# A four-layer graph network on one core: the score term and the tanh of the relational layer change places

## The chip, the cores and the metric

The kernel runs on one core of a Trainium2 chip. The metric is the device time of one execution in microseconds (us); the median of three runs is quoted. Engines are named TensorE (PE in the profile, its weight loads PEld), VectorE (DVE), ScalarE (ACT), GpSimd (POOL) and SyncE (SP). Each has its own stream of instructions, executed in order; a wait stands in that stream, so whatever is behind it waits too. Engines meet only over semaphores.

## The reference

A table of 12,500 nodes with 32 features goes through four graph layers, each ahead of which it is normalised, and each of which adds to it. There are 200,000 edges, sorted by their target node. What matters here is the second layer:

```python
x = h[src]
y = h[dst]
c = w_comp[etype]                                   # 86 relations x 16 bases
xb = jnp.einsum('ei,bio->ebo', x, weight)           # 16 products of 32 features for each edge
msg = jnp.einsum('eb,ebo->eo', c, xb)
x_hat = x @ A1_w.T + A1_b
y_hat = y @ A2_w.T + A2_b + rel_emb[etype]
a = jnp.tanh(jax.nn.relu(jnp.sum(x_hat * y_hat, axis=-1) / scale))
nei = jax.ops.segment_sum(a[:, None] * msg, dst, num_segments=N)
```

The other three layers are a gather of source rows, a simple function of each, and a sum by target node.

## The kernel before

Nodes lie in 98 blocks of 128. Edges are cut into steps of 128, one edge per partition; four steps are a *lot* (HB = 4), two lots a *pair*, and a turn of the relational layer's loop (`body1` on each engine) takes four lots, two pairs. There are 104 turns (NARROW), the last written outside the loop.

For the relational layer the products of each node with all 16 bases, and x_hat, are worked out once for each node and written to a table in memory, 544 numbers of four bytes a row (ROW1). So in the loop, for each lot:

- GpSimd gathers the rows of the four steps, one indirect DMA for a step (L511, 128 rows of 2176 bytes), into `g1` (part of `arena`). It waits for `row_used[k]` first: the buffer has room for one turn, and the product that reads a lot's rows last frees them for the same lot of the next turn.
- SyncE broadcasts the four steps' target and relation numbers to all partitions (L433, 256 KB), once ScalarE's selector of that lot (`sel_ready`) has freed the buffer.
- ScalarE makes from them the distances (L722) and from these the 0/1 selectors (L729, L731); it also makes the one-hot matrices of the target nodes (L743, L750). It copies the selected terms out of PSUM into `yc` (`copy_yc`, L710), copies the next indices (L582), and takes the tanh of the scores (`attention`, L716).
- TensorE selects relation coefficients and target terms with the selectors (`edge_terms`, L1375 and L1377, into one PSUM bank, which L710 frees), and adds the messages to the nodes (`scatter1`, L1269, 16 matmuls for a pair).
- VectorE, for a pair: the coefficients (L1131, needs the tanh), two products of gathered rows with coefficients (`products`, L1138, even lot into `arena`, odd lot into `tT`), and two reductions over the 16 bases (`messages`, L1144). For the pair that comes next it also makes the score: the product x_hat * y_hat (`score_terms`, L1116, waits for both lots' gathers and for `yc`) and its sum (`score_sum`, L1121).

In the order of the program the pair that comes next has its score made in the pair before it. ScalarE works ahead too: in the step of lot k it makes the selectors of four lots on, copies the terms of three lots on, and, where k is odd, takes the tanh of the pair that begins one lot on. The order is written out by hand; no scheduler changes it.

Of the kernel before, what the change touches and what calls it, by code (L numbers as in the profile page):

```python
# [82 lines left out]
def gnn(nc, x_in, src, dst, edge_attr, etype, weight, W0, b0, eps0, W1, wcomp, wself, A1, A1b, A2, A2b,  # L83
# [11 lines left out]
    with ctx:  # L95
# [139 lines left out]
        def after(i, k, n, end):  # L235

            return None if end and k + n >= LOTS else (i + (k + n) // LOTS, (k + n) % LOTS)
# [307 lines left out]
        def _(act):  # L545
# [88 lines left out]
            def next_lot(i, k, end):  # L634

                act.wait_ge(gathered1[k], i * 64 + 64)
                if not end:
                    narrow_lot(i + 1, k)
# [68 lines left out]
            def copy_yc(i, k):  # L707
                act.wait_ge(yc_done[k], i + 2)
                act.wait_ge(coef_ready[k // 2], i + 1)
                nc.scalar.copy(yc[:, k], ps7).then_inc(yc_copied, 1)  # L710

            def attention(i, p):

                act.wait_ge(score_ready[p], i + 1)
                w = slice(2 * p * HB, (2 * p + 2) * HB)
                nc.scalar.activation(att[:, w], score[:, w], ACT.Tanh, scale=float(D) ** -0.5).then_inc(att_ready[p], 1)  # L716

            def selector_distances(i, k):

                act.wait_ge(steps_loaded[k], i * 16 + 16)  # L720
                act.wait_ge(sel_ready[(k - 1) % LOTS], i + (1 if k == 0 else 2))
                nc.scalar.activation(off[:, :, :, :], rowb[:, k], ACT.Abs, scale=-1.0, bias=part[:, 0:1]  # L722
                                     ).then_inc(off_ready[k], 1)

            def selectors(i, k):

                act.wait_ge(off_ready[k], i + 1)
                act.wait_ge(yc_done[k], i + 1)
                nc.scalar.activation(nodeT[:, k], off[:, :, 0, :], ACT.Relu, scale=-1.0, bias=ones[:, 0:1]  # L729
                                     ).then_inc(node_sel_ready[k], 1)  # L730
                nc.scalar.activation(relT[:, k], off[:, :, 1, :], ACT.Relu, scale=-1.0, bias=ones[:, 0:1]  # L731
                                     ).then_inc(sel_ready[k], 1)

            def body1(i, end):
                for k in range(LOTS):
                    ahead = [after(i, k, n, end) for n in range(5)]
                    if k == 0:
                        next_lot(i, 0, end)
                    if k + 1 < LOTS:
                        next_lot(i, k + 1, end)  # L740

                    for u in range(HB):
                        last = nc.scalar.activation(away[:, u, :], iota[:, :], ACT.Abs, scale=-1.0,  # L743
                                                    bias=tabs[:, DLOC, bass.ds(i * BODY + (k * HB + u), 1)])
                    last.then_inc(away_ready[k], 1)
                    if ahead[4]:
                        selector_distances(*ahead[4])
                    act.wait_ge(away_ready[k], i + 1)
                    act.wait_ge(mm_done[k], i + 1)
                    nc.scalar.activation(onehot[:, k], away[:, :, :], ACT.Relu, scale=-1.0, bias=ones[:, 0:1]  # L750
                                         ).then_inc(onehot_ready[k], 1)
                    if ahead[4]:
                        selectors(*ahead[4])
                    if ahead[3]:
                        copy_yc(*ahead[3])
                    if k % 2 == 1 and ahead[1]:
                        attention(ahead[1][0], ahead[1][1] // 2)
                    act.wait_ge(onehot_ready[k], i + 1)

            for b in range(BANKS):  # L760
# [7 lines left out]
            with act.Fori(0, NARROW - 1) as i:  # L768
                body1(i, False)
            body1(NARROW - 1, True)  # L770
            norm(2, 0)
            lots(2)
# [6 lines left out]
        def _(dve):  # L779
# [329 lines left out]
            def score_terms(i, p, first=False):  # L1109

                for k in (2 * p, 2 * p + 1):
                    dve.wait_ge(gathered1[k], i * 64 + 64)
                dve.wait_ge(yc_copied, i * LOTS + (2 * p + 3))
                if not first:
                    dve.wait_ge(score_ready[1 - p], i + p)
                tt(yprod[:, :, :], pair(p, g1)[:, :, MSG:ROW1], pair(p, yc)[:, :, BASES:YC], ALU.mult  # L1116
                   ).then_inc(yprod_ready[p], 1)

            def score_sum(i, p):
                dve.wait_ge(yprod_ready[p], i + 1)  # L1120
                nc.vector.reduce_sum(score[:, 2 * p * HB:(2 * p + 2) * HB], yprod[:, :, :], AX.X  # L1121
                                     ).then_inc(score_ready[p], 1)

            def coefficients(i, p):


                dve.wait_ge(att_ready[p], i + 1)
                for k in (2 * p, 2 * p + 1):
                    dve.wait_ge(mm_done[k], i + 1)
                w = slice(2 * p * HB, (2 * p + 2) * HB)  # L1130
                nc.vector.scalar_tensor_tensor(pair(p, coef), att[:, w].unsqueeze(2).to_broadcast([P, 2 * HB, BASES]),  # L1131
                                               0.0, pair(p, yc)[:, :, 0:BASES], ALU.max, ALU.mult
                                               ).then_inc(coef_ready[p], 1)

            def products(i, k):

                dve.wait_ge(msg_ready[(k - 2) % LOTS], i + (1 if k < 2 else 2))
                tt(prods[k % 2][:, :, :, :], g1[:, k, :, 0:MSG].rearrange("p u (o b) -> p u o b", o=D),  # L1138
                   coef[:, k].unsqueeze(2).to_broadcast([P, HB, D, BASES]), ALU.mult).then_inc(row_used[k], 1)

            def messages(i, k):
                dve.wait_ge(row_used[k], i + 2)
                dve.wait_ge(mm_done[k], i + 1)
                nc.vector.reduce_sum(msg[:, k], prods[k % 2][:, :, :, :], AX.X).then_inc(msg_ready[k], 1)  # L1144

            def body1(i, end):
                for k in (0, 2):
                    ahead = after(i, k, 2, end)
                    if ahead:
                        ahead = (ahead[0], ahead[1] // 2)  # L1150
                    coefficients(i, k // 2)
                    dve.wait_ge(coef_ready[k // 2], i + 2)
                    products(i, k)
                    products(i, k + 1)
                    messages(i, k)
                    if ahead:
                        score_terms(*ahead)
                        score_sum(*ahead)
                    messages(i, k + 1)

            score_terms(0, 0, first=True)
            score_sum(0, 0)
            with dve.Fori(0, NARROW - 1) as i:
                body1(i, False)
            body1(NARROW - 1, True)
            scattered(1)
            step(cp(iota_ps, iota[:, :]))
# [276 lines left out]
```

## Time and profile before

| | |
|---|---|
| runs | 8497.6, 8505.08, 8513.25 us, median 8505.08 |
| profiled execution | 8497.6 us, span 8495.7 us |
| busy over the span | PE 55%, DVE 52%, ACT 26%, POOL 73% |
| granted TensorE clock over the span | 0.51 of full speed |
| DMA | 726.39 MB, mean 86 GB/s |

The busy shares are means over four layers with different limits. In three of the layers GpSimd issues small gathers and the other engines wait a good part of the time; in the relational layer, which lies between some 2250 and 4420 us of the span, VectorE, ScalarE and the DMA engines are far busier than in the mean, so that layer has to be read by itself. "Idle before" in a row is the time that the engine stood still ahead of an instruction, and the name behind the arrow is what ended it. Matmuls are pipelined, so their busy time overlaps.

### The profile page before, as it was taken

Reading aid. Unit: us, or ns where it says so; the run is one execution under the profiler, and the core shown is the slowest. Engines: PE = TensorE matmul, PEld = TensorE weight load, DVE = VectorE, ACT = ScalarE, POOL = GpSimd, SP = SyncE. Lnnn points to the kernel's source line nnn. Section 1 sums busy time; section 2 is a strip of 40 time slices with the busy share of each in tenths; the row PEclk is TensorE's granted clock in tenths of the full one; section 3 lists DMA queues with packets and bytes.
Section 4 is the critical chain, followed back from the end, with each engine's and each line's share of the span. In section 5 each row is a group of like instructions: output and inputs, shape, how many; then the busy total and the mean of one; then the engine's idle time right before and its main releaser. Section 6 shows DMA issues by size and latency. Waiting matters only on the chain. (4 is left out here: it accounts for less than half of the span.)

```text
span 8495.7 us, 104883 instructions
## 1 busy us (share of the span) xinstructions
PE 4664.6 (55%) x23835; PEld 4122.1 (49%) x23836; DVE 4391.3 (52%) x8833; ACT 2228.0 (26%) x5812; POOL 6214.1 (73%) x6577
## 2 busy tenths in 40 slices
PE   4555555555777777777874444444445444444444
PEld 3444444444577777777763333333333333333333
DVE  6555555555699999999982222222223222222222
ACT  1000000001688888888860000000000000000000
POOL 6777777775777777777757777777775777777776
PEclk6555555555655555555555555555555555555555
DMA  4111111111788888888860000000000000000001
GB/s 85 26 26 26 26 26 26 26 26 39 252 263 264 262 264 263 264 263 262 266 202 13 13 13 13 13 13 13 13 13 18 13 13 13 13 13 13 13 13 19
DMA packets 599594, 726.39 MB, mean 86 GB/s; under 512 B 339548, under 2 KB 433308, under 8 KB 596385
## 3 DMA queue, kind: packets, MB, share of 16 engines
q0 software_dynamic: 290064, 544.60, 24.3%
q1 hardware_dynamic: 309497, 181.39, 7.7%
q8 instruction: 16, 0.26, 0.0%
q14 instruction: 17, 0.14, 0.0%
HBM read 685.53 MB, written 40.64 MB: 85 GB/s over the span
## 5 line engine op out<-in xcount | busy, mean ns | idle before, releaser
L511 POOL DMA_INDIRECT lanes<-table,idx x4764 | 4513.6, 947 | 1548.1 <-issue 1451.0
L1277 PE MATMUL ps<-arena 128*128 128x128 f32 x9528 | 2718.7, 458 | 3219.0 <-DVE arena L1005 2331.4
L1277 PEld LDWEIGHTS ps<-arena 128*128 128x128 f32 x9528 | 2268.4, 328 | 3631.0 <-issue 3556.1
L1005 DVE TENSOR_TENSOR arena<-lanes,ps 128x512 f32<-128x512 f32 x794 | 546.0, 688 | 2853.0 <-DMA lanes<-table,idx 2853.0
L511 POOL DMA_INDIRECT arena<-table,idx x1664 | 1580.9, 950 | 595.6 <-issue 514.6
L586 ACT COPY idx<-tabs 128x4 int32 (+1 forms) x1191 | 228.2, 193 | 5718.8 <-DMA lanes<-table,idx 5714.0
L992 DVE TENSOR_TENSOR arena<-ps,node 128x512 f32<-128x512 f32 (+1 forms) x1588 | 1048.0, 680 | 0.0
L1377 PE MATMUL ps<-t,arena 128*128 x3328 | 955.2, 402 | 0.0
L1377 PEld LDWEIGHTS ps<-t,arena 128*128 128x128 f32 x3328 | 860.2, 318 | 0.0
L1269 PE MATMUL ps<-lanes 128*128 128x32 f32 x3328 | 752.2, 402 | 123.8 <-issue 113.5
L1269 PEld LDWEIGHTS ps<-lanes 128*128 128x128 f32 x3328 | 725.4, 330 | 150.5 <-issue 150.5
L1375 PEld LDWEIGHTS ps<-relparts,arena 128*128 128x128 bf16 x4992 | 593.9, 171 | 365.5 <-ACT arena L710 354.4
L1375 PE MATMUL ps<-relparts,arena 128*128 128x48 bf16 x4992 | 510.4, 219 | 337.8 <-ACT arena L710 337.8
L1020 DVE TENSOR_TENSOR lanes<-lanes 128x128 f32<-128x128 f32 x397 | 119.5, 301 | 976.4 <-DMA lanes<-table,idx 963.9
L743 ACT ACTIVATE arena<-iota,tabs 128x128 f32<-128x128 f32 x1664 | 531.7, 391 | 0.0
L1138 DVE TENSOR_TENSOR arena<-arena,ps 128x2048 f32<-128x2048 f32 x208 | 475.6, 2286 | 7.1
L1138 DVE TENSOR_TENSOR tT<-arena,ps 128x2048 f32<-128x2048 f32 x208 | 474.2, 2280 | 0.0
L1144 DVE TENSOR_REDUCE lanes<-arena 128x128 f32<-128x2048 f32 x208 | 473.8, 2278 | 0.0
L1144 DVE TENSOR_REDUCE lanes<-tT 128x128 f32<-128x2048 f32 x208 | 473.3, 2275 | 0.0
L722 ACT ACTIVATE arena<-arena,part 128x1024 f32<-128x1024 bf16 x416 | 472.0, 1135 | 0.3
L1030 DVE SCALAR_TENSOR_TENSOR arena<-lanes,ps 128x128 f32<-128x128 f32 x1588 | 344.4, 277 | 0.0
L1280 PE MATMUL ps<-lastrow,arena 128*128 128x8 bf16 x1588 | 339.9, 214 | 0.0
(201 smaller groups left out, 2887.0 us busy)
## 6 DMA issues: line engine op xcount, KB each, us to landing
arena<-step_rows SPq DMA_DIRECT2D x416, 256.0 KB, 4.7
lanes<-table,idx POOLq DMA_INDIRECT x4764, 2.4
arena<-table,idx POOLq DMA_INDIRECT x1664, 4.4
table<-arena SPq DMA_DIRECT2D x24, 1088.0 KB
lanes<-in_edge_attr SPq DMA_DIRECT2D x384, 64.0 KB
table<-h SPq DMA_DIRECT2D x18, 256.0 KB, 2.4
edge_rows<-arena SPq DMA_DIRECT2D x1, 2496.0 KB, 8.4
lanes<-self_loop_table,selfi POOLq DMA_INDIRECT x98, 2.4
```

Source lines behind the costliest of these rows:

```text
L511: pool.indirect_dma_start(out=into, out_offset=None, in_=tableD[l], in_offset=bass.IndirectOffsetOnAxis(ap=index, axis=0)).then_inc(there, 16)
L722: nc.scalar.activation(off[:, :, :, :], rowb[:, k], ACT.Abs, scale=-1.0, bias=part[:, 0:1]).then_inc(off_ready[k], 1)
L743: last = nc.scalar.activation(away[:, u, :], iota[:, :], ACT.Abs, scale=-1.0, bias=tabs[:, DLOC, bass.ds(i * BODY + (k * HB + u), 1)])
L992: tt(to[:, k], iota_ps.unsqueeze(1).to_broadcast([P, HB, P]), node[:, bass.ds(i * ROUND + (EXN + k * HB), HB)].unsqueeze(2).to_broadcast([ ...
L1005: tt(wmsg[:, k], rows_[:, k].unsqueeze(2).to_broadcast([P, HB, WB, D]), factors[:, k].unsqueeze(3).to_broadcast([P, HB, WB, D]), ALU.mult) ...
L1030: last = nc.vector.scalar_tensor_tensor(wmsg[:, k, u], total[:, k % LOTS, u].unsqueeze(1).to_broadcast([P, WB, D]), 0.0, mask[:, k, u].uns ...
L1138: tt(prods[k % 2][:, :, :, :], g1[:, k, :, 0:MSG].rearrange("p u (o b) -> p u o b", o=D), coef[:, k].unsqueeze(2).to_broadcast([P, HB, D, ...
L1144: nc.vector.reduce_sum(msg[:, k], prods[k % 2][:, :, :, :], AX.X).then_inc(msg_ready[k], 1)
L1269: last = mm(ps[:, bass.ds(w[u], D)], onehot[:, k, u, :], msg[:, k, u], start=False, stop=True, skip_group_check=True)
L1277: last = mm(ps[:, bass.ds(w[u], WB * D)], onehotw[:, k, u, :], wmsg[:, k, u].rearrange("p w f -> p (w f)"), start=False, stop=True, skip_g ...
L1375: mm(ps7[:, u, :], relT[:, k, u, :], relparts[:, part_, :], start=(part_ == 0), stop=False, skip_group_check=True)
L1377: last = mm(ps7[:, u, BASES:YC], nodeT[:, k, u, :], yf[:, bass.ds(w[u], D)], start=False, stop=True, skip_group_check=True)
```

## The change

Two places are written in another order; nothing is added or removed. On ScalarE `attention` (odd lots) stands ahead of `copy_yc`. On VectorE the score term and the score sum of the next pair stand ahead of the even lot's `messages`, where they stood between the two.

```diff
@@ -751,10 +751,10 @@
                     if ahead[4]:
                         selectors(*ahead[4])
+                    if k % 2 == 1 and ahead[1]:
+                        attention(ahead[1][0], ahead[1][1] // 2)
                     if ahead[3]:
                         copy_yc(*ahead[3])
-                    if k % 2 == 1 and ahead[1]:
-                        attention(ahead[1][0], ahead[1][1] // 2)
                     act.wait_ge(onehot_ready[k], i + 1)
@@ -1152,10 +1152,10 @@
                     products(i, k)
                     products(i, k + 1)
-                    messages(i, k)
                     if ahead:
                         score_terms(*ahead)
                         score_sum(*ahead)
+                    messages(i, k)
                     messages(i, k + 1)
```

On VectorE, the first pair of a turn in the loop's body, with the semaphores that each instruction waits for (`gathered1_3` and `gathered1_2` are the gathers of the next pair's two lots, `scatter_done` the scatter matmuls of a lot, `gathered_used` the name of `row_used`):

```order
 L1138 TENSOR_TENSOR arena<-arena,ps 128x2048 [waits msg_ready_2,coef_ready_0]
 L1138 TENSOR_TENSOR tT<-arena,ps 128x2048 [waits msg_ready_3]
-L1144 TENSOR_REDUCE lanes<-arena 128x128 [waits scatter_done_0,gathered_used_0]
 L1112 ISA
 L1113 ISA [waits gathered1_3,gathered1_2]
 L1116 TENSOR_TENSOR arena<-arena 128x256 [waits score_ready_0,yc_copied]
 L1121 TENSOR_REDUCE arena<-arena 128x8 [waits yprod_ready_1]
+L1144 TENSOR_REDUCE lanes<-arena 128x128 [waits scatter_done_0,gathered_used_0]
 L1144 TENSOR_REDUCE lanes<-tT 128x128 [waits scatter_done_1,gathered_used_1]
 L1131 SCALAR_TENSOR_TENSOR ps<-arena 128x128 [waits scatter_done_3,scatter_done_2,attention_ready_1]
```

The reduction of the even lot moved from ahead of the wait for the gathers to behind the sum; the reduction of the odd lot and the coefficients stand where they stood.

On ScalarE, the end of an odd lot's step and the beginning of the even lot's after it, before:

```order
L729 ACTIVATE arena<-arena,ones 128x512
L731 ACTIVATE arena<-arena,ones 128x512
L710 COPY arena<-ps 128x192
L716 ACTIVATE arena<-arena 128x8
L582 ISA
L582 COPY idx<-tabs 128x4
```

and now:

```order
L729 ACTIVATE arena<-arena,ones 128x512
L731 ACTIVATE arena<-arena,ones 128x512
L716 ACTIVATE arena<-arena 128x8
L710 COPY arena<-ps 128x192
L582 ISA
L582 COPY idx<-tabs 128x4
```

The tanh (L716) and the copy out of PSUM (L710) changed places; the selectors ahead of them and the copy of the indices behind them did not move.

## Rows read from the trace of the kernel before

**Rows 1.** Busy time by stretch, the narrow loop: us, then each engine's.
```profile
core 0: us, PE busy (x) PEld busy (x) DVE busy (x) ACT busy (x) POOL busy (x), PEclk, DMA share, GB/s
2252.00:4414.00 2162.00, 1706.70 (x11543) 1652.72 (x11543) 2050.80 (x1451) 1865.52 (x4347) 1565.54 (x1648) 0.50 0.85 262
```

**Rows 2.** Instances of line L1138, whole span: duration in ns, starts in us.
```profile
L1138 DVE TENSOR_TENSOR arena<-arena,ps x208: 2286/2286/2289, 2252.2 to 4412.0; 128x2048 f32<-128x2048 f32 x104
```

**Rows 3.** Timeline of VectorE, 3004 to 3028 us: start, duration, engine, line, [idle before].
```profile
3004.35 2.29 DVE L1138 TENSOR_TENSOR arena<-arena,ps 128x2048 f32<-128x2048 f32 x1
3006.55 2.28 DVE L1138 TENSOR_TENSOR tT<-arena,ps 128x2048 f32<-128x2048 f32 x1
3008.75 2.28 DVE L1144 TENSOR_REDUCE lanes<-arena 128x128 f32<-128x2048 f32 x1
3011.30 0.42 DVE L1116 TENSOR_TENSOR arena<-arena 128x256 f32<-128x256 f32 x1 [0.27 <-DMA arena<-table,idx]
...
3012.09 2.27 DVE L1144 TENSOR_REDUCE lanes<-tT 128x128 f32<-128x2048 f32 x1
3014.28 0.29 DVE L1131 SCALAR_TENSOR_TENSOR ps<-arena 128x128 f32<-128x128 f32 x1
3014.61 2.29 DVE L1138 TENSOR_TENSOR arena<-arena,ps 128x2048 f32<-128x2048 f32 x1
...
3021.60 0.43 DVE L1116 TENSOR_TENSOR arena<-arena 128x256 f32<-128x256 f32 x1 [0.31 <-DMA arena<-table,idx]
...
3024.92 2.29 DVE L1138 TENSOR_TENSOR arena<-arena,ps 128x2048 f32<-128x2048 f32 x1
```

**Rows 4.** Timeline of GpSimd, 3005.5 to 3018 us.
```profile
3007.41 0.94 POOL L511 DMA_INDIRECT arena<-table,idx  x1 [0.55 <-issue]
3008.66 0.95 POOL L511 DMA_INDIRECT arena<-table,idx  x1 [0.30 <-issue]
...
3016.16 0.95 POOL L511 DMA_INDIRECT arena<-table,idx  x1 [0.30 <-issue]
3017.68 0.94 POOL L511 DMA_INDIRECT arena<-table,idx  x1 [0.56 <-issue]
```

**Rows 5.** Waits, 2400 to 3800 us: us in total, times, longest us.
```profile
POOL arena L511 <- issue: 331.5, 1012, 2.1
...
DVE arena L1116 <- DMA arena<-table,idx: 60.4, 75, 1.9
POOL arena L511 <- DVE arena L1138: 49.9, 58, 1.3
```

**Rows 6.** DMA issues of GpSimd, 3016 to 3017 us: the median us to landing is last.
```profile
arena<-table,idx POOLq DMA_INDIRECT x1, 5.2
```

**Rows 7.** Instances of tile arena on GpSimd, 2400 to 3800 us.
```profile
L511 POOL DMA_INDIRECT arena<-table,idx x1073: 940/946/1167, 2399.3 to 3799.2; - x179
...
DMA to landing us min/median/max: 3.6/4.4/5.9
```

**Rows 8.** Timeline of SyncE, 3015 to 3018 us.
```profile
3016.80 0.33 SPq L433 DMA_DIRECT2D arena<-step_rows  x1
```

**Rows 9.** DMA issues of GpSimd, 3014.8 to 3015 us.
```profile
arena<-table,idx POOLq DMA_INDIRECT x1, 3.6
```

**Rows 10.** Timeline of ScalarE, 3005.5 to 3018 us.
```profile
3011.11 0.30 ACT L710 COPY arena<-ps 128x192 f32<-128x192 f32 x1
3012.21 0.21 ACT L716 ACTIVATE arena<-arena 128x8 f32<-128x8 f32 x1 [0.80 <-DVE arena L1121]
...
3015.92 0.71 ACT L731 ACTIVATE arena<-arena,ones 128x512 bf16<-128x512 f32 x1
3016.54 0.29 ACT L710 COPY arena<-ps 128x192 f32<-128x192 f32 x1
```

**Rows 11.** Timeline of TensorE, 3009 to 3013.5 us.
```profile
3009.85 3.62 PE L1269 MATMUL ps<-lanes 128*128 128x32 f32 x16 [0.31 <-issue]
3013.28 0.31 PE L1375 MATMUL ps<-relparts,arena 128*128 128x48 bf16 x3
```

## The prediction, made before the changed kernel was run

> **What bounds the kernel now.** Only the relational layer is touched, so its stretch of the trace is what I read. First the table of stretches [rows 1]: in the 2162 us that the narrow loop takes, VectorE is busy for 2050.8 us (95%), TensorE 79%, ScalarE 86%, GpSimd 72%, the DMA engines 85%. Next the instances of the product line, L1138 [rows 2]: 208 of each form, the first starting at 2252.2 and the last at 4412.0. A turn of the loop serves two pairs of lots, so 207 pair steps fill 2159.8 us: 10.43 us for a pair, 20.87 us for a turn.
>
> Then VectorE's timeline [rows 3]. One pair step reads: product (lot even) 3004.35, product (odd) 3006.55, reduction of the even lot 3008.75, the score term L1116 at 3011.30 after 0.27 us idle that a gather ended, and the next pair's first product at 3014.61. Instructions that follow without a wait start 2.20 us apart (3006.55 to 3008.75), though each lasts 2.28. Without its wait L1116 would have started at 3010.95, so the step's own work is 10.26 - 0.35 = 9.91 us, and VectorE alone would turn in 19.8 us, not 20.87.
>
> GpSimd's timeline [rows 4] says where the rest comes from. A pair's eight gathers start 1.25 us apart, and the first of them (3007.41) starts 0.77 us after the pair's even product ended (3004.35 + 2.29 = 3006.64); the next burst likewise: 3017.68 against 3014.61 + 2.29 = 3016.90, 0.78. That product is the last reader of the rows of the buffer, so it starts the burst for the same lots of the next turn. The last gather of the burst starts at 3016.16, 8.75 us after the first, and L1116 of that pair starts at 3021.60 [rows 3], 5.44 us later, again with an idle time that a gather ended. Its first product starts at 3024.92 and ends at 3027.21, 5.61 us after L1116's start. That closes a ring of waits over one turn:
>
> product ends, 0.77 to the first gather, 8.75 to the last gather's start, 5.44 until it has landed and L1116 starts, 5.61 to the end of the next product of this pair: 20.57 us.
>
> The mean turn is 20.87, so this ring sets the time, with 0.30 us for the turns in which GpSimd halts inside a burst (its longest idle time is 2.1 us) and for pairs that run outside the ring. The waits agree [rows 5]: in 1400 us, about 134 pair steps, L1116 waited 75 times for a gather, GpSimd 58 times for the even product. A pair that lands early waits for nothing; its neighbour pays.
>
> **The change, part by part.** *VectorE.* No instruction is added or removed. L1116 and the sum L1121 of the next pair, which stood behind the even lot's reduction L1144, now stand ahead of it; this is so in both halves of the body, so 206 times and in the one step outside the loop. The even reduction has no wait of its own to hide (its two semaphores come from a product that is done and from a scatter of the turn before) and nobody waits for it early. But L1116 waits for the eight gathers, and behind it on VectorE now stand two reductions instead of one. What was ahead of the wait, covering 2.2 us of the gathers' flight, now comes after it. In the ring, the stretch from L1116's start to the end of the product grows by that one reduction: 5.61 + 2.19 = 7.80 us (2.19 is the spacing from 3012.09 to 3014.28 of the other reduction in [rows 3]). The product still releases the gathers, so nothing of the burst starts earlier relative to it. The new ring is 0.77 + 8.75 + X + 7.80 = 17.32 + X, where X is the time from the last gather's start to L1116's start.
>
> *What X becomes.* Before it was 5.44, of which 5.2 is the landing [rows 6] and 0.26 the rest (3021.60 - 3016.16 - 5.18). Over 1073 gathers the landing is 3.6 at least, 4.4 in the median and 5.9 at most [rows 7]. The long ones are those beside a broadcast of step rows: the gather at 3016.16 starts 0.64 us ahead of the broadcast issued at 3016.80 [rows 8] and took 5.2; the one at 3014.91, 1.9 us ahead of it, took 3.6 [rows 9]. So the phase decides. The broadcast is issued 0.2 us after selector L731 on ScalarE, and ScalarE runs from the score on: sum, tanh L716 at 3012.21, then the distances and selectors up to L731 at 3015.92, ended 3016.63 [rows 10]; the broadcast is thus 4.6 us behind L716. Take the start of the even reduction before (3008.75) as the zero of a step, where both products are out. The last gather starts at +7.41. Afterwards L1116 starts at w, with w the new wait, L716 at w + 0.9, the broadcast 4.6 + 0.2 later (0.2 for the copy L710 that now stands behind L716): w + 5.7. With a turn near 22.7, w = 11.35 - 9.91 = 1.4, and the broadcast goes out at +7.1, 0.3 us ahead of the last gather. That is still beside it, so I keep a long landing, a little under today's 5.2 since the traffic per us falls by 8%: 5.0, X = 5.26.
>
> Turn: 17.32 + 5.26 = 22.58, and 0.2 of the 0.30 for GpSimd's halts, which fall into the ring as before: 22.78 us. That is 1.91 us more than 20.87, over 103 turns 197 us. The lower end: landing 3.6 each time gives 17.32 + 3.86 + 0.2 = 21.38, +53 us; the upper end, 5.9 each time, 23.68, +289 us. The median landing, 4.4, gives 22.18, +135 us.
>
> *ScalarE.* The tanh L716 now stands ahead of the copy L710 (the looked-up terms out of PSUM). Alone this is worth nothing: the coefficients L1131 at 3014.28 come 1.9 us after the tanh has ended (3012.21 + 0.21), covered by a reduction, and afterwards by two. What it can cost: L710 frees the PSUM bank for the next selection matmuls, and now waits for the score as well. TensorE is in its 16 scatter matmuls from 3009.85 to 3013.47, +1.1 to +4.7 of the step [rows 11], and the next selection matmuls stand behind them. The copy would end at w + 0.9 + 0.15 + 0.3 = +2.8, 1.9 us before that cover is gone. The other copy, the one that the next L1116 needs, ends at +7.4 or so, and that L1116 comes at 11.35 + 1.4 = +12.7: 5 us to spare. I cost this edit at nothing from both sides, and the queue of SP follows L731 as worked out above. Nor is the tanh a new wait: scatter results that L1131 also needs are there at +4.7 plus a hand-over, and L1131 comes at 1.4 + 0.8 + 4.4 = +6.6.
>
> **Sum.** The profiled execution took 8497.6 us (span 8495.7). 8497.6 + 197 = 8695; the median of the three runs lies 7.5 us above it, so 8702, which I round to **8700 us**.
>
> **The rivals.**
> *The busiest engine sets the time.* VectorE is busy 95% of the stretch and its work is the same: 9.91 us a pair whatever the order, so the kernel stays at 8505. For it: the share. Against it: 20.87 is 1.05 us over VectorE's work, and L1116's idle time is ended by gathers in 75 of some 134 steps [rows 5]. The Trainium skill (Perfetto Trace Analysis, Identifying the Most-Contended Engine) has the engine of the highest occupancy as the one to judge by; by that alone this change is worth zero. Chance 4%.
>
> *Not slower: the gathers land so much earlier that the ring opens.* With fewer bytes per us and bursts that no longer touch, the landing shrinks. The point from which it decides is exact: 17.32 + X falls under 20.87 when X is under 3.55, a landing of 3.3 or less. If it got to 2.6, the ring would be 20.2 us, under what GpSimd needs for 16 gathers (20.0 and the handshakes, 20.6): 0.27 us a turn gained, 28 us, 8477. Against it: of 1073 landings none was under 3.6 [rows 7]. The Trainium skill (DMA: Bandwidth & Descriptors, Anatomy of one DMA — SWDGE path) puts such a transfer at 2.0 us plus its bytes over 436 GB/s, an estimate of 2.6 us for the 278,528 bytes of a gather; here no landing comes near it, so the trace does not bear it out under this load. Chance 4%.
>
> *Slower, but by less: the broadcast slips out of the last gather's way.* If ScalarE is 1 us later or earlier than I place it, the landing is 3.6 to 4.0 instead of 5.0; at 3.8 the turn is 21.58, +0.71, 73 us: 8578. For it: the early landings of today are real [rows 9]. Against it: w itself grows with the landing, which pulls the broadcast back beside the gather. Chance 10%.
>
> *Slower by more: ScalarE or TensorE joins the ring*, because the copy behind the tanh holds the selection matmuls. It decides once the copy ends later than +4.7, that is from w = 3.3 on, and each us beyond costs a us a pair, at 0.5 us 103 us more: 8800. Chance 4%.
>
> **How the numbers follow.** Forecast 78%, its own range 8620 to 8770 (landing 4.2 to 5.7). I widen the low end to 8600 for a part of the third case and leave the rest outside. A change under 0.2%, 17 us, can't be told from none. Slower 0.92 (forecast, third and fourth case), same 0.05, faster 0.03.
>
> **What would show it.** Right: L1138's 207 steps take about 11.4 us each; L1116 idle some 1.4 us in nearly every step, ended by a gather; the first gather still 0.77 us behind the even product; GpSimd's longer idle time before each burst (1.3 us and more); VectorE's busy share of the loop down to 87%; the other layers unchanged. Wrong: landings under 3.6, L1116 ended by L710, or an idle time in front of L1131 or L1144.

## The result, and the profile after

The changed kernel takes 8662.46 us (median of five runs, 8660.35 to 8673.08) against 8505.08 before (8496.61 to 8513.8): a ratio of 1.0192, 95% interval 1.0181 to 1.0203. It is slower by 157 us of the medians. The profiled execution took 8675.0 us with a span of 8673.2, 177.5 above the span before.

The stretches of the changed kernel, in the columns of [rows 1]: the narrow loop first, then, from a second view, what lies ahead of it and behind it.

```profile
2253.00:4579.00 2326.00, 1706.66 (x11543) 1652.57 (x11543) 2056.26 (x1452) 1871.55 (x4347) 1566.14 (x1648) 0.50 0.81 243
...
0.00:2253.00 2253.00, 1233.88 (x5704) 1008.33 (x5706) 1162.58 (x4511) 187.85 (x636) 1656.20 (x1753) 0.53 0.22 46
4579.00:8673.00 4094.00, 1734.21 (x6590) 1466.89 (x6590) 1176.77 (x2872) 174.78 (x831) 3002.00 (x3176) 0.50 0.09 14
```

The loop grew from 2162 to 2326 us, 164 us, with the same instructions and, to within 0.3%, the same busy time of VectorE; its share fell from 95% to 88%. The granted TensorE clock is 0.50 in both. The stretch behind the loop holds the same instructions and is 4094 us against 4081 (4414 to 8495 us before): the profiled execution is 12.5 us above its own median, and I take that part as scatter between runs, since nothing in it was changed. Line L1138 in the columns of [rows 2]:

```profile
L1138 DVE TENSOR_TENSOR arena<-arena,ps x208: 2286/2286/2290, 2253.3 to 4576.7; 128x2048 f32<-128x2048 f32 x104
```

207 pair steps in 2323.4 us are 11.22 us each, 22.45 us a turn against 20.87. VectorE's timeline, as [rows 3]:

```profile
3005.64 2.29 DVE L1138 TENSOR_TENSOR arena<-arena,ps 128x2048 f32<-128x2048 f32 x1
3007.85 2.28 DVE L1138 TENSOR_TENSOR tT<-arena,ps 128x2048 f32<-128x2048 f32 x1
3011.76 0.43 DVE L1116 TENSOR_TENSOR arena<-arena 128x256 f32<-128x256 f32 x1 [1.63 <-DMA arena<-table,idx]
3012.22 0.42 DVE L1121 TENSOR_REDUCE arena<-arena 128x8 f32<-128x256 f32 x1
3012.55 2.27 DVE L1144 TENSOR_REDUCE lanes<-arena 128x128 f32<-128x2048 f32 x1
3014.75 2.27 DVE L1144 TENSOR_REDUCE lanes<-tT 128x128 f32<-128x2048 f32 x1
3016.94 0.29 DVE L1131 SCALAR_TENSOR_TENSOR ps<-arena 128x128 f32<-128x128 f32 x1
3017.26 2.29 DVE L1138 TENSOR_TENSOR arena<-arena,ps 128x2048 f32<-128x2048 f32 x1
```

and GpSimd's, as [rows 4]:

```profile
3008.71 0.95 POOL L511 DMA_INDIRECT arena<-table,idx  x1 [0.81 <-DVE arena L1138]
...
3017.47 0.95 POOL L511 DMA_INDIRECT arena<-table,idx  x1 [0.30 <-issue]
3020.33 0.95 POOL L511 DMA_INDIRECT arena<-table,idx  x1 [1.91 <-DVE arena L1138]
```

Both reductions now stand behind the wait: from L1116's start (3011.76) to the end of the next even product (3017.26 + 2.29 = 3019.55) it is 7.79 us, where it was 5.61. The first gather still starts 0.78 us behind the even product (3005.64 + 2.29 = 3007.93, then 3008.71; and 3019.55, then 3020.33). So GpSimd, which went from burst to burst with 0.5 us between, stands idle for 0.8 and 1.9 us here. The waits, as [rows 5], over 2600 to 3800 us (107 pair steps):

```profile
POOL arena L511 <- DVE arena L1138: 140.8, 93, 2.6
DVE arena L1116 <- DMA arena<-table,idx: 133.1, 103, 2.8
```

L1116 waits for a gather in 103 of 107 steps, 1.29 us on the mean each time, and GpSimd waits for the even product ahead of 93 bursts. Neither L1131 nor L1144 waits for anything.

### The profile page after: what moved, and what is told of

Its sections match the earlier page's. It is cut to its first block and busy times, and to the rows that moved or that the text cites. A ratio compares the mean times of both kernels' runs of the same rounds, so it can differ in the third digit from the quotient of the medians.

```text
span 8673.2 us, 104883 instructions
## 1 busy us (share of the span) xinstructions
PE 4674.7 (54%) x23835; PEld 4127.8 (48%) x23836; DVE 4395.6 (51%) x8833; ACT 2234.2 (26%) x5812; POOL 6224.3 (72%) x6577
## 5 line engine op out<-in xcount | busy, mean ns | idle before, releaser
L1138 DVE TENSOR_TENSOR arena<-arena,ps 128x2048 f32<-128x2048 f32 x208 | 475.6, 2286 | 7.1
L1138 DVE TENSOR_TENSOR tT<-arena,ps 128x2048 f32<-128x2048 f32 x208 | 474.1, 2279 | 0.0
L1144 DVE TENSOR_REDUCE lanes<-tT 128x128 f32<-128x2048 f32 x208 | 473.3, 2275 | 0.0
L1144 DVE TENSOR_REDUCE lanes<-arena 128x128 f32<-128x2048 f32 x208 | 473.3, 2275 | 0.0
```

## The experiments

All start from the kernel before or the changed one and keep every computation. The kernel before was run again beside each set, and the ratios are to it.

**One half of the change at a time.** The first has only VectorE's half:

```diff
                     products(i, k + 1)
-                    messages(i, k)
                     if ahead:
                         score_terms(*ahead)
                         score_sum(*ahead)
+                    messages(i, k)
                     messages(i, k + 1)
```

> Only VectorE's half of the change: the score ahead of the even reduction, ScalarE's order as before. Ring of waits (even product ends, gathers, score, two reductions, next even product): the whole change is this half, so 8655 to 8680 us as with both halves, L1116 idle some 1.2 us in every pair step. Rival (the tanh ahead of the copy out of PSUM costs or gives part of it): more than 10 us away from that, below it if the copy behind the tanh held TensorE, above it if the tanh's earlier place helped.

Measured: 8657.17 us, ratio 1.0195 (1.0178 to 1.0212), against 1.0192 for the whole change. The second has only ScalarE's half:

```diff
+                    if k % 2 == 1 and ahead[1]:
+                        attention(ahead[1][0], ahead[1][1] // 2)
                     if ahead[3]:
                         copy_yc(*ahead[3])
-                    if k % 2 == 1 and ahead[1]:
-                        attention(ahead[1][0], ahead[1][1] // 2)
```

> Only ScalarE's half of the change: the tanh ahead of the copy out of PSUM, VectorE's order as before. Ring of waits: neither stands in the ring, so 8490 to 8515 us, the same as before; the most that could move is the phase of the broadcasts by 0.2 us. Rival (the copy is held by the score and TensorE's selection matmuls come late): 20 us and more above before, with L1116 or L1131 idle until ScalarE or TensorE.

Measured: 8498.74 us, ratio 1.0006 (0.9997 to 1.0016), no difference that can be told. The loss is VectorE's half.

**More behind the wait, and less.** If the ring of waits is right, the time must follow what stands between L1116 and the end of the next even product, in both directions. One kernel puts the score ahead of the odd product:

```diff
                     products(i, k)
-                    products(i, k + 1)
-                    messages(i, k)
                     if ahead:
                         score_terms(*ahead)
                         score_sum(*ahead)
+                    products(i, k + 1)
+                    messages(i, k)
                     messages(i, k + 1)
```

> The score ahead of the odd product, so that one product and both reductions stand behind the wait. Ring of waits: 2.2 us more in the ring than in the changed kernel, and the odd lot's gathers start up to 0.5 us late because its product now stands behind the wait: 24.7 to 25.3 us a turn against 22.5, so 8890 to 8960 us. Rival (the time lost does not grow with what stands behind the wait, for instance because landings shorten with the lower load or the loss is a fixed cost of the wait): 8660 to 8760 us.

Measured: 8999.6 us, ratio 1.0600 (1.0582 to 1.0618). The rival that the loss doesn't grow is out; but it grew by 40 us more than the highest that I had given. VectorE's timeline of this kernel:

```profile
3010.53 0.43 DVE L1116 TENSOR_TENSOR arena<-arena 128x256 f32<-128x256 f32 x1 [2.43 <-DMA arena<-table,idx]
3010.99 0.42 DVE L1121 TENSOR_REDUCE arena<-arena 128x8 f32<-128x256 f32 x1
3011.33 2.28 DVE L1138 TENSOR_TENSOR tT<-arena,ps 128x2048 f32<-128x2048 f32 x1
3013.53 2.28 DVE L1144 TENSOR_REDUCE lanes<-arena 128x128 f32<-128x2048 f32 x1
3015.72 2.28 DVE L1144 TENSOR_REDUCE lanes<-tT 128x128 f32<-128x2048 f32 x1
3018.38 0.30 DVE L1131 SCALAR_TENSOR_TENSOR ps<-arena 128x128 f32<-128x128 f32 x1 [0.38 <-PE ps L1269]
3018.72 2.29 DVE L1138 TENSOR_TENSOR arena<-arena,ps 128x2048 f32<-128x2048 f32 x1
```

From L1116 to the product's end it is now 10.48 us (3018.72 + 2.29 - 3010.53), 0.5 more than the product and two reductions account for: L1131 waits for TensorE's scatter, in 206 of 208 steps, because `scatter_pair` waits for the odd product (`row_used`), and that product is now late too. In a turn this comes once into the ring. The burst itself is longer as well, 9.34 us on the mean for 8.92 in the changed kernel, as the odd lot's gathers wait for the late odd product. The turn is 25.71 us.

The other kernel puts the score behind both reductions:

```diff
                     messages(i, k)
+                    messages(i, k + 1)
                     if ahead:
                         score_terms(*ahead)
                         score_sum(*ahead)
-                    messages(i, k + 1)
```

> The score of the next pair behind both reductions (before: between them; in the change: ahead of both). Ring of waits: the score's start to the end of the next even product shrinks by a further 2.19 us to 3.4 us, the ring to 0.8 + 8.9 + 5.4 + 3.4 = 18.5 us and it no longer binds; L1116 waits for no gather. What binds then is VectorE's own 19.8 us plus the tanh, which nothing covers any more: 0.4 to 0.5 us idle ahead of L1131 in each pair, so 20.7 to 21.1 us a turn, 8485 to 8530 us in all. Rival (VectorE's order as such costs, whatever stands behind the wait; or the gathers set a rate of their own): L1116 still waits for a gather in most steps and the time is 8500 or above with no idle time ahead of L1131.

Measured: 8532.44 us, ratio 1.0050 (1.0033 to 1.0066), just over the range I gave; the turn is 21.18 us. As expected L1116 waits for no gather at all. What holds VectorE instead, over 2600 to 3800 us:

```profile
DVE ps L1131 <- PE ps L1269: 51.2, 57, 0.9
...
DVE ps L1131 <- ACT arena L716: 15.7, 57, 0.3
```

The tanh, now uncovered, costs 0.28 us in every second pair, and in the others L1131 waits 0.9 us for the scatter. The part that I had left out is, as I read the timeline, a chain through three engines: a later score makes a later tanh, and behind the tanh ScalarE makes selectors and the copy L710, TensorE's selection matmuls wait for that copy, and the scatter stands behind them on TensorE:

```profile
3006.90 0.30 ACT L710 COPY arena<-ps 128x192 f32<-128x192 f32 x1
3007.26 0.30 PE L1375 MATMUL ps<-relparts,arena 128*128 128x48 bf16 x3 [1.71 <-ACT arena L710]
3009.49 3.60 PE L1269 MATMUL ps<-lanes 128*128 128x32 f32 x16
...
3013.50 0.21 ACT L716 ACTIVATE arena<-arena 128x8 f32<-128x8 f32 x1 [2.04 <-DVE arena L1121]
...
3013.74 0.30 DVE L1131 SCALAR_TENSOR_TENSOR ps<-arena 128x128 f32<-128x128 f32 x1 [0.28 <-ACT arena L716]
...
3017.70 0.71 ACT L731 ACTIVATE arena<-arena,ones 128x512 bf16<-128x512 f32 x1
3018.32 0.29 ACT L710 COPY arena<-ps 128x192 f32<-128x192 f32 x1
3018.67 0.30 PE L1375 MATMUL ps<-relparts,arena 128*128 128x48 bf16 x3 [3.34 <-ACT arena L710]
3020.90 3.60 PE L1269 MATMUL ps<-lanes 128*128 128x32 f32 x16
...
3024.64 0.34 DVE L1131 SCALAR_TENSOR_TENSOR ps<-arena 128x128 f32<-128x128 f32 x1 [0.90 <-PE ps L1269]
```

In the first pair the copy lets the selection start at 3007.26, the scatter runs from 3009.49 to 3013.09, and the coefficients of that pair (3013.74) wait for the tanh (3013.50) alone. Behind that tanh come the selectors (the last, L731, at 3017.70) and then the copy at 3018.32. In the next pair the selection starts at 3018.67, the scatter runs from 3020.90 to 3024.50, and L1131 at 3024.64 has waited for it. So the score can be too early for the gathers and too late for the scatter.

**Between the two.** The odd reduction is cut by steps and the score put into the cut, so that the second part covers the tanh. `messages` is given the range of steps; its first part has the waits, its last one tells TensorE:

```diff
                     messages(i, k)
+                    messages(i, k + 1, slice(0, 2))
                     if ahead:
                         score_terms(*ahead)
                         score_sum(*ahead)
-                    messages(i, k + 1)
+                    messages(i, k + 1, slice(2, HB))
```

> The odd lot's reduction is cut in two halves of two steps each; the score of the next pair stands between the halves, 1.1 us later than before, and the second half (1.1 us) covers the tanh. Ring of waits: 20.9 - 1.1 = 19.8 us with the halts of GpSimd, which no longer binds; what is left is GpSimd's 16 gathers (20.04 us and 0.2 of halts) and VectorE's 19.9 us: 20.2 to 20.5 us a turn, 8430 to 8470 us. Rival (the last experiment's other wait, scatter ahead of the coefficients, comes with every us by which the score is later): L1131 idle until TensorE in most pairs and 8490 us or more.

Measured: 8435.65 us, ratio 0.9933 (0.9916 to 0.9949). With three steps ahead of the score and one behind:

> As with the halves, but three of the odd reduction's four steps stand ahead of the score and one (0.55 us) behind it. Ring of waits: further open, 19.2 us; it can't gain any more, since GpSimd binds at 20.2. If the score's lateness brings the wait for the scatter, as with the score behind both reductions (8532 us), it shows here in part: L1131 idle 0.2 to 0.5 us until TensorE in every second pair, 8450 to 8500 us, above the version with halves. Rival (only the uncovered tanh cost time there): the same as with halves.

Measured: 8469.03 us, ratio 0.9977 (0.9967 to 0.9986). The waits over 2600 to 3800 us, first with halves, then with three steps and one (TensorE's lines are 4 numbers on, L1273 is the scatter):

```profile
POOL arena L511 <- DVE arena L1138: 14.9, 49, 0.3
...
DVE arena L1116 <- DMA arena<-table,idx: 9.1, 13, 1.3
```

```profile
DVE ps L1131 <- PE ps L1273: 32.9, 54, 0.6
...
DVE arena L1116 <- DMA arena<-table,idx: 4.6, 6, 1.4
```

With halves neither wait is left to speak of: 0.08 us a pair for the gathers, none for the scatter, and the turn is 20.31 us (2 x (4350.1 - 2248.0) / 207, from line L1138's first and last start). With the score another 0.55 us later the wait for the scatter is there, in every second pair and up to 0.6 us, and about two thirds of the gain are gone (19 us left of 52). So the halves gained as I had expected. With three steps and one the tanh is still covered, no wait for it is in the view, and time is lost all the same; so in the kernel with the score last the uncovered tanh was not all that cost time.

**What makes a landing long.** The prediction's other term was X, from the last gather's start to L1116. In these two kernels SyncE holds back the broadcast for the even lots until ScalarE has made the next lot's distances, some 2.6 us more; all else is the changed kernel (first) or the kernel before (second). The broadcast of the odd lots still follows, now 1.8 us behind that of the even lots where it was some 4.3.

```diff
+            def step_rows(i, k, late):
+                sp.wait_ge(sel_ready[k], i + 1)
+                if late and k % 2 == 0:
+                    sp.wait_ge(off_ready[k + 1], i)
+                sp.dma_start(...)                       # as before
+            for k in range(LOTS):
+                step_rows(0, k, False)
-            with sp.Fori(0, NARROW) as i:
+            with sp.Fori(1, NARROW) as i:
                 for k in range(LOTS):
-                    sp.wait_ge(sel_ready[k], i + 1)
-                    sp.dma_start(...)
+                    step_rows(i, k, True)
```

> The changed kernel, but the broadcast of the even lots' step rows waits some 2.6 us longer, until ScalarE has made the next lot's distances; it is issued 2 us or more behind the last gather of a burst instead of 0.5 us ahead of it. If the broadcast beside the last gather makes its landing long, the time from its start to L1116 falls from 4.95 to 4.1 to 4.4 us and the turn by as much: 8570 to 8610 us. Rival (a landing is long from the gathers' own traffic): 4.9 us as before and 8650 to 8680 us.

Measured: 8571.24 us, ratio 1.0093 (1.0076 to 1.0110).

> The kernel before with the same later broadcast. If the broadcast makes the landing long: last gather's start to L1116 falls from 5.4 to 4.4 or less where it binds, the ring to 19.6 us, and GpSimd's own 16 gathers bind: 20.2 to 20.5 us a turn, 8430 to 8470 us, faster than before. Rival (the gathers' own traffic): 8490 to 8515 us.

Measured: 8418.04 us, ratio 0.9912 (0.9895 to 0.9928), the fastest of all so far, and a little better than the range that I gave; the kernel before took 8487.87 beside it, 17 us less than in the first runs.

One burst of the changed kernel with the late broadcast (its lines are 7 numbers on, L1123 is L1116, L518 the gather, L434 the broadcast): its last gather, the broadcast, the score.

```profile
3018.48 0.95 POOL L518 DMA_INDIRECT arena<-table,idx  x1 [0.31 <-issue]
...
3020.79 0.33 SPq L434 DMA_DIRECT2D arena<-step_rows  x1
...
3022.56 0.42 DVE L1123 TENSOR_TENSOR arena<-arena 128x256 f32<-128x256 f32 x1 [1.40 <-DMA arena<-table,idx]
```

From the last gather's start to the score it is 4.08 us. In the changed kernel the last gather at 3017.47 has its broadcast 0.37 us behind it, and L1116 starts 4.99 us after it:

```profile
3017.84 0.33 SPq L433 DMA_DIRECT2D arena<-step_rows  x1
...
3022.46 0.43 DVE L1116 TENSOR_TENSOR arena<-arena 128x256 f32<-128x256 f32 x1 [0.71 <-DMA arena<-table,idx]
```

The landings of the gathers, 2400 to 3800 us, in the last line of the tile's view (that of the kernel before stands in [rows 7]). The changed kernel, then the changed kernel with the late broadcast, then the kernel before with it:

```profile
DMA to landing us min/median/max: 3.6/4.2/5.3
```

```profile
DMA to landing us min/median/max: 3.4/3.8/5.7
```

```profile
DMA to landing us min/median/max: 3.5/3.9/4.6
```

Over the 208 bursts without the first eight and the last two, the mean X is 4.13 us in the changed kernel with the late broadcast and 4.96 without it; in the kernel before it is 4.24 with and 5.41 without. The broadcast now goes out 2.4 us behind the last gather's start on the mean, in both kernels; it was 0.5 us ahead of it in the changed kernel and 0.7 us behind it in the kernel before. X is the landing only where L1116 waits for it. The landing of the last gather itself, over the bursts for which the trace has it, falls from 4.72 to 3.81 us in the changed kernel and from 4.85 to 3.78 in the kernel before. The bytes and the gathers are the same and the traffic per us is higher with the late broadcast, since the turns are shorter, so it is the broadcast beside the last gather that makes its landing long.

L1116's waits over 2600 to 3800 us, first in the kernel before, then in the same with the late broadcast:

```profile
DVE arena L1116 <- DMA arena<-table,idx: 52.3, 64, 1.9
```

```profile
DVE arena L1123 <- DMA arena<-table,idx: 14.2, 10, 2.8
```

10 waits for 64. Its turn is 20.18 us.

**Both at once.** The late broadcast and the halves together, on the kernel before:

> Both openings of the ring at once, on the kernel before: the odd reduction in halves around the score, and the even lots' broadcast later. Ring of waits: each alone already brought the turn down to what GpSimd needs for 16 gathers (20.0 us and 0.2 of halts), so the two do not add up: 8410 to 8435 us, no more than 15 us below the late broadcast alone (8418), and L1116 waits for a gather in under one pair in ten. Rival (each takes its own share of a loss that has room left): the sum of both, 8360 to 8385 us.

Measured: 8418.27 us, ratio 0.9911 (0.9894 to 0.9927), the same as the late broadcast alone. Its turn is 20.11 us. The waits, 2600 to 3800 us:

```profile
POOL arena L518 <- issue: 276.0, 893, 1.0
PEld ps L1386 <- ACT arena L717: 245.0, 119, 2.8
PE ps L1386 <- ACT arena L717: 229.2, 119, 2.7
ACT arena L723 <- DVE arena L1128: 101.2, 115, 1.5
```

No wait of VectorE's is in this view, and GpSimd waits for almost nothing but its own issuing: 16 gathers at 1.25 us are 20.0 us. Neither opening of the ring gives anything on top of the other. VectorE is at its own limit here too:

```profile
3007.21 2.29 DVE L1145 TENSOR_TENSOR arena<-arena,ps 128x2048 f32<-128x2048 f32 x1
...
3017.17 2.29 DVE L1145 TENSOR_TENSOR arena<-arena,ps 128x2048 f32<-128x2048 f32 x1
```

That is a pair step without a wait, 9.96 us, or 19.9 us a turn of 20.11. Which of the two engines holds the other in the last 0.2 us is not shown. Either opening by itself beats both kernels.

## Why the prediction was right, and where it was off

- *The ring of waits sets the turn.* Right. Its pieces afterwards, on the mean of 198 bursts, are 0.81 to the first gather, 8.92 for the burst with its halts, 4.96 for X and 7.79 to the product's end: 22.48 us for a forecast of 22.78; over all 207 steps the turn is 22.45. That the pieces add up to the turn proves nothing: each starts where the one ahead of it ends, so they do in any kernel. With both openings they are 2.17, 8.81, 4.52 and 4.61, 20.11 us, and this ring does not bind there. What shows the ring is that its two joints are waits, L1116 for a gather in 103 of 107 steps and GpSimd for the product ahead of 93 of the bursts, and that the time moved with its pieces. The time rose with what stands behind the wait (8999.6, 8662, 8505) and fell when less stood there (8435.65), until another wait took over, and the late broadcast shortened the turn in both orders, by 0.8 and 0.7 us.
- *The reduction moved into the ring costs 2.19 us.* Right: 5.60 became 7.79 on the mean.
- *X would be 5.26 us, from a landing of 5.0.* This step missed: X was 4.96, a landing of 4.7. The phase was placed right to a fraction of a us (the last gather started 0.46 us behind the broadcast on the mean, for 0.3 forecast), but I took the landing from where the gather starts ahead of its broadcast. In the trace of the kernel before, gathers that start up to 1 us ahead of a broadcast land after 5.1 us on the mean, those up to 1 us behind one after 4.6. In the changed kernel the last gathers within 1 us of a broadcast, on either side, land after 4.8, and those 1 to 2 us behind one after 4.5. 0.30 us too much in each of 103 turns is 31 us of the 38 between 8700 and 8662; in the loop alone the trace has 164 us for 197 forecast.
- *Before, 0.2 of the 0.30 us for halts stays.* Right in size, though the 0.30 was not all halts. In the kernel before, the pieces are 0.96, 8.91, 5.41 and 5.60 us: the halts (15 bursts of 198 take over 9.5 us from first gather to last) make the burst 0.16 us longer than 8.75, and the first gather comes 0.19 us later than 0.77, for GpSimd was often still at the burst ahead (it waited for the product ahead of 58 of some 134 bursts [rows 5]). In the changed kernel these are 0.17 and 0.04.
- *ScalarE's half is worth nothing.* Right: ratio 1.0006, within its interval of one.
- *The busiest engine sets the time.* Out. VectorE's busy time is the same to 0.3% and the loop 7.6% longer. By the Trainium skill's rule (Perfetto Trace Analysis, Identifying the Most-Contended Engine) VectorE, with the highest share at 95%, was the engine to judge by; but the missing 5% was not slack to be moved about, it was the ring's remainder.
- *The gathers land so much earlier that the ring opens.* Out for this change; it needed a landing of 3.3 and the least seen was 3.6. What a shorter landing gives is real all the same, only that it came from the broadcast and not from fewer bytes per us: with the broadcast out of the way the mean X fell below 4.3, and on the kernel before, where the ring was only 0.8 us above GpSimd's limit, that was enough.
- *The broadcast slips out of the last gather's way* did not happen by itself. When it was made to, in the changed kernel, the time was 8571, near the 8578 of that rival.
- *ScalarE or TensorE joins the ring.* Out for this change. In the kernels with the score first or last, and in part in the one with three steps ahead of it, TensorE did join, by another way than the one I named: through the scatter ahead of L1131, not through the selection matmuls' bank alone.

## What to carry to other kernels

In this loop the instruction that waits did best as late in its engine's order as its reader allows, since what stands ahead of it is cover and what stands behind it is delay. When two engines at 70 and 95% both have small gaps, write the waits between them as one ring, with a number for each piece, and look whether each joint of it is a wait; only then does the sum tell what a move is worth before anything is run. Then look for the slowest engine's floor (here 16 x 1.25 us), because the ring can give back no more than down to it, and find the latest place before the next wait (here the scatter) turns up.

## What the runs showed that I had not expected

- A broadcast of 256 KB issued within about 1 us of a gather adds about 1 us to the gather's landing (4.85 against 3.78 us for the last of a burst), at a DMA share of only 0.85. Moving one issue by 2.6 us was worth 0.9% of the kernel.
- The halts of GpSimd inside a burst have a fixed place: in the kernel before and in the changed one it is the second gather of every thirteenth burst, each 104 gathers, that starts 2.8 to 3.0 us after the one ahead of it and not 1.25. With the late broadcast, on the kernel before, the same gathers start 2.05 to 2.35 us after theirs, and with the halves as well 1.75 to 1.9 us at most of these places and 1.25 at two of the 15. So their length depends on the timing around them, and their place does not. What makes them was not tried and stays open.
- The window for the score is narrow: of the six places that it had in VectorE's order, the last three lie within 1.1 us of one another and give 8435.65, 8469.03 and 8532.44 us, and the order before, 1.1 us ahead of the first of them, 8488 to 8505.
